# Product with V and the turning of o on four column strips of 32; the first spread of q ahead of a normalisation

## The diff under test

Both products get four column strips of 32 stationary columns in place of two of 64, with the same streams: twice as many matmuls, each on half the columns. At the start the spread of q of tile 0 goes ahead of the normalisation of tiles 1 to 3 on VectorE, and on TensorE the turning of these three tiles goes behind the first scores.

```diff
@@ weigh @@
                 for n in range(PAIRS):
-                    for par in range(2):
-                        r4, j = n // 2, 2 * (n % 2) + par
-                        last = mm(pv_ps[par * S:(par + 1) * S, n, :, :], p_t[:, r4, j * S:(j + 1) * S],
+                    for strip in range(Q4):
+                        r4, j = n // 2, 2 * (n % 2) + strip // 2
+                        c = j * S + strip % 2 * QR
+                        last = mm(pv_ps[strip * QR:(strip + 1) * QR, n, :, :], p_t[:, r4, c:c + QR],
                                   v2[:, t, Q4 * r4 + j, :, :], start=True, stop=True)
@@ turn_o @@
                 for b in range(2):
-                    for par in range(2):
-                        last = mm(a_ps[par * S:(par + 1) * S, b * S:(b + 1) * S], o_sb[:, b, :],
+                    for strip in range(Q4):
+                        par, low = strip // 2, strip % 2
+                        last = mm(a_ps[strip * QR:(strip + 1) * QR, b * S:(b + 1) * S], o_sb[:, b, low * QR:(low + 1) * QR],
                                   ident[:, par * S:(par + 1) * S], start=True, stop=True)
@@ TensorE, the start @@
             project_v(t_ps[:, 1, :], 0, GT).then_inc(v_done, 1)
-            turn_xn(t_ps[:, 2, :], 1, GT)
 
             for t in range(TILES):
                 w, o, x = t - LAG_PV, t - LAG_PROJ, t - LAG_TURN
                 scores(t)
                 if t == 0:
+                    turn_xn(t_ps[:, 2, :], 1, GT)
                     pe.wait_ge(xt_out, 2)
-                    pe.wait_ge(spread_done, 1)
                     project_q(b_ps[:, 0:3 * P], 1, GT)
@@ VectorE, the start @@
             measure(1, GT, 2)
-            normalise(1, GT, 2)
             dve.wait_ge(early_in, 16)
             dve.wait_ge(q_done, 1)
             spread(b_ps[:, 0:P], 0)
+            normalise(1, GT, 2)
             dve.wait_ge(x_in[2], 16)
             measure(GT, 2 * GT, 3)
```

## The computation

```python
# xattn, on _layernorm(x) and ctx
q, k, v = q_tokens @ Wq.T, kv_tokens @ Wk.T, kv_tokens @ Wv.T     # each split in 16 heads
attn = softmax(einsum('bhqd,bhkd->bhqk', q, k) * scale)
out = einsum('bhqk,bhkd->bhqd', attn, v)                          # the product with V
x = x + out.transpose(0, 2, 1, 3).reshape(B, T_q, 128) @ Wo.T
# ffn, on _layernorm(x)
expert_idx = argmax(x @ Wr); p_max = max(softmax(x @ Wr))
x = x + p_max * (gelu(x @ W1[e] + b1[e]) @ W2[e] + b2[e])         # e = expert_idx
```

## The kernel as it stood

| what | us |
|---|---|
| median of three runs | 174.21 |
| profiled execution, its own time | 173.94 |
| its span in the profile | 172.2 |
| TensorE busy, multiplying / loading weights | 143.2 / 118.6 |
| VectorE / ScalarE / GpSimd busy | 100.5 / 75.6 / 63.6 |
| 48 to 97 us (attention loop): TensorE / VectorE / ScalarE busy | 46.77 / 27.95 / 22.24 of 49 |
| product with V, whole run: multiplying / loading weights | 17.9 / 16.7 |

### Its profile

The page is one execution under the profiler, slowest core; times in us unless marked ns, Lnnn a source line. Parts: engine busy times, 40 slices in busy tenths (PEclk is TensorE's granted clock), DMA queues, the critical chain, the costliest instruction groups (busy, mean ns, idle before and its releaser), DMA issues.

```text
span 172.2 us, 5773 instructions
## 1 busy us (share of the span) xinstructions
PE 143.2 (83%) x2261; PEld 118.6 (69%) x2261; DVE 100.5 (58%) x368; ACT 75.6 (44%) x200; POOL 63.6 (37%) x97
## 2 busy tenths in 40 slices
PE   6678779999999999999999755618999999999910
PEld 2346658886877778878787642107999999999810
DVE  5497637674535743377576456841576767777510
ACT  2445523652465335633343314003667766767600
POOL 5320502451910005703744244600154444544650
PEclk9999999999999999999999965765999999999995
DMA  4999999999992011200111000133441110001100
GB/s 129 284 304 416 437 427 372 352 356 347 313 311 79 4 17 26 71 20 4 35 37 34 1 16 16 59 82 90 121 111 28 31 33 19 29 15 41 33 3 0
DMA packets 19083, 21.97 MB, mean 128 GB/s; under 512 B 2598, under 2 KB 17449, under 8 KB 18800
## 3 DMA queue, kind: packets, MB, share of 16 engines
q1 hardware_dynamic: 7376, 10.11, 17.8%
q10 hardware_dynamic: 10432, 9.36, 17.3%
q0 software_dynamic: 1248, 2.14, 4.0%
HBM read 8.71 MB, written 11.31 MB: 116 GB/s over the span
## 4 chain that ended last, share of the span: by engine, by line
PE 72%; DVE 6%; issue 6%; DMA 5%; ACT 5%; POOL 2%; ACTq 0%; SPq 0%; POOLq 0%; DVEq 0%
PE s_ps L544 14%; PE t_ps L553 12%; PE s_ps L358 10%; PE b_ps L392 9%; PE t_ps L369 4%; PE b_ps L417 4%; PE t_ps L379 4%; PE a_ps L401 4%; DMA rows<-in_x 3%; ACT k L589 2%; PE a_ps L408 2%; PE s_ps L287 2%; PE s_ps L282 2%; PE s_ps L299 2%; PE t_ps L536 1%
## 5 line engine op out<-in xcount | busy, mean ns | idle before, releaser
L1003 POOL DMA_INDIRECT out_x<-res,to_row x23 | 22.4, 974 | 33.6 <-DVE to_row L861 30.9
L718 DVE TENSOR_REDUCE m_pad<-s_ps 128x16 f32<-128x1024 f32 x16 | 19.6, 1225 | 18.1 <-PE s_ps L358 17.9
L544 PE MATMUL s_ps<-xf_t,w_now 128*128 128x128 f32 x184 | 26.2, 288 | 1.5 <-DVE w_now L869 0.8
L673 ACT ACTIVATE hid_t<-s_ps,w_now 128x128 f32<-128x128 f32 x92 | 26.2, 374 | 0.5 <-PE s_ps L544 0.5
L544 PEld LDWEIGHTS s_ps<-xf_t,w_now 128*128 128x128 f32 x184 | 23.7, 202 | 2.7 <-ACT xf_t L665 1.8
L553 PE MATMUL t_ps<-w,hid_t 128*128 x184 | 24.4, 276 | 0.4 <-ACT hid_t L673 0.4
L553 PEld LDWEIGHTS t_ps<-w,hid_t 128*128 128x128 f32 x184 | 22.4, 192 | 0.6 <-issue 0.6
L987 POOL DMA_INDIRECT x_sorted<-rows,dest x16 | 16.0, 1002 | 13.9 <-DVE rows L773 9.0
L650 ACT ACTIVATE p_t<-t_ps 128x1024 f32<-128x1024 f32 x16 | 16.4, 1025 | 10.0 <-PE t_ps L379 9.9
L392 PE MATMUL b_ps<-v,p_t 128*64 128x18 f32 x512 | 17.9, 211 | 3.0 <-issue 2.5
L869 DVE COPY w_now<-w 128x516 f32 x23 | 10.5, 456 | 16.5 <-ACT hid_t L673 15.2
(11 more groups left out here) (123 smaller groups left out, 218.1 us busy)
## 6 DMA issues: line engine op xcount, KB each, us to landing
x_sorted<-still ACTq DMA_DIRECT2D x1, 8512.0 KB, 45.5
w<-in_w SPq DMA_DIRECT2D x1, 2064.0 KB, 18.6
w<-in_w SPq DMA_DIRECT2D x1, 2048.0 KB, 23.3
v<-q_diag SPq DMA_DIRECT2D x1, 1728.0 KB, 12.1
gathered<-x_sorted SPq DMA_DIRECT2D x23, 66.5 KB, 1.9
kv_in<-in_kv_in SPq DMA_DIRECT2D x1, 576.0 KB, 9.5
rows<-in_x SPq DMA_DIRECT2D x1, 512.0 KB, 10.5
b<-in_b SPq DMA_DIRECT2D x1, 512.0 KB, 12.8
```

What stands on the lines that cost most here:

```text
L544: last = mm(s_ps[:, k, c * P:(c + 1) * P], w1_now[:, k, c * P:(c + 1) * P], xf_t[:, k, :], start=True, stop=True)
L673: last = go(hid_t[:, k, c * P:(c + 1) * P], s_ps[:, k, c * P:(c + 1) * P], ACT.Gelu, bias=w1_now[:, k, F + c:F + c + 1])
L718: v.reduce_max(m_pad[:, :].rearrange("p (r u) -> p r u", r=Q4)[:, :, 0:Q4], s_ps[:, :, :].rearrange("p h (y u k) -> p (h y) u k", y=2, k=S ...
L1003: g_.indirect_dma_start(out=a["out"], out_offset=bass.IndirectOffsetOnAxis(ap=to_row[:, j:j + 1].bitcast(u32), axis=0), in_=res[:, j % NG, ...
```

## On the chip

The edit cost 5.5% of the run time.

The changed kernel takes 183.99 us (median of four runs) against 174.24 us before: a ratio of 1.0551, 95% interval 1.0526 to 1.0576. The change is slower by some 9.7 us, where 4.8 us less were forecast. Its profiled execution took 183.89 us, with a span of 182.1 us.

A forecast was written before the change was run, and what follows sets the result against it. TensorE was taken to set the time in the attention loop, its product with V bound by weight loads. 4.5 us from that product and 0.3 us from the start sum to 4.8 us less: 169.4 us, range 167.0 to 173.6 us.

The forecast's parts named there:

- The product with V: Attention loop, TensorE: four strips load side by side, 0.60 us instead of 0.90, 4.5 us less over some 15 rounds.
- The 16 ns a record: Product with V: pace of record starts, seen in the product with pick, that may bind; 64 records would need 1.0 us.
- The turning of o: Attention loop, TensorE: each strip has the same four streams of 64 columns, so its 0.38 us stays.
- The start: Ahead of the first maximum: first spread fits into VectorE's 0.98 us wait; up to 0.6 us freed, 0.3 us counted.
- The way to the other side: Product with V: 28 ns a record whatever its width, 1.8 us for 64, time 188 us; slower given 0.09.

## Looking back

### Why the prediction was wrong

**The product with V: right in size.** The prediction read from loads of 64 and 128 columns (138 and 187 ns) that two column strips load side by side, and put the product with V on four strips at 0.60 us instead of 0.90. In rounds at full clock that no stall broke, its piece of the chain took 0.58 to 0.74 us, where it took 0.90 to 1.11 before. With light DMA traffic seven rounds on four strips took 36.74 us and on two strips 38.81 us, 0.30 us less in each, which is the forecast amount. The Trainium skill, "TensorEngine Tiling (Array Packing)", section Key Properties, says that different tiles can execute weight loads and matmuls in parallel; this case's trace agrees: on four strips loads that are recorded with 110 ns on average start 9 ns apart (64 records in 0.55 to 0.58 us, counting from the first start to the last), where on two strips records started 28 to 29 ns apart. The 16 ns a record at which the prediction feared that the starts would bind did not bind. But the recorded loads did not halve with their columns, as the prediction had reckoned (110 ns against 138), and what sets the 9 ns, the loads or the starts, was not tested.

**The turning of o: right.** It was forecast to stay at 0.38 us, and takes 0.36.

**The delivery of the instructions: the step that failed.** The sum has no term for it. The prediction asked how fast TensorE can start records, and took the answer from a place where it had its instructions at hand. It never asked how fast they arrive. The change adds 80 instructions to a round (64 in the product, 16 in the turning of o, each record with its weight load), and the program of TensorE arrives by DMA, one packet for 256 instructions, in the same stretch in which the buffer of sorted rows is cleared, the weights of the experts are loaded and the DMA engines are full (shares of 1.0 and more, 314 to 389 GB/s, up to 49 us). There TensorE got 126 to 128 records in 5.8 to 7.0 us, 19.8 in a microsecond on average (633 in 31.97 us), whatever it could have executed. The kernel before lived just below that pace without showing it. Its windows behind its one long stall (stretch, us, TensorE busy and records, granted clock, DMA share, GB/s):

```profile
28.39:40.65 12.26, 11.54 (x252) 1.00 1.09 355
40.65:48.00 7.35, 7.34 (x135) 1.00 1.05 324
```

It used 20.6 and 18.4 records in a microsecond, nearly all of it busy. With four strips and light traffic TensorE used 29.7 (1,092 in 36.74 us) without one stall of note. So under the early traffic a round with more instructions took longer, though its work was shorter.

**The main cause, with its number.** In the changed kernel TensorE stood still for 11.76 us between 20 and 55 us in waits that no engine explains, against 2.55 us before. That is 9.2 us more, and the two spans differ by 9.9; six shorter products should have given 1.8 us back in that stretch, while the lower clock behind the first stall took about as much (an estimate: 0.24 of 6.99 us). Four things show that these are waits for the program: each of the six ends 1.2 to 1.5 us behind the landing of a packet of 256 instructions; they come 252 to 256 instructions apart and four of the six stand in the middle of products that the change didn't touch; with the clearing cut to a quarter and the expert loads moved behind 65 us, those between 23 and 55 us vanished and one of 2.87 us came up at 79.44 us beside the moved loads; and with 16-bit exponentials and values, which need half as many instructions for the product with V on the same four strips, 6.15 us were left under the full traffic, and the kernel took 0.9797 of the time before (0.9717 to 0.9877). A packet's own transfer took 0.9 to 1.1 us in that stretch, so what the traffic lengthens comes ahead of it. How long a packet waits in its queue stays open, as the trace doesn't show when it was asked for.

The Trainium skill, "Runtime: NRT & Kernel Launch", section Instruction fetch mechanics, says that instructions are refilled in blocks of 16 KiB, 256 instructions, through a DMA queue of the engine, and calls the cost of crossing a block mostly hidden. The trace agrees with the block (five packets more, of 16,384 bytes each, for 1,279 instructions more). That the cost is hidden does not hold here with the DMA engines full, and without traffic only up to a pace: at a DMA share of 0.03 TensorE used 29.7 records in a microsecond without a stall of note, but in the kernel with four strips from round 8 on it used 44 in a microsecond for 2.84 us at a share of 0.06, and then stood still for 0.99 us.

**What a stall leaves behind.** Behind the first stall the granted clock averaged 0.76 from 23.10 to 30.09 us. Timeline of TensorE in the changed kernel, behind that stall and one round later:

```profile
24.70 0.65 PE L403 MATMUL a_ps<-early,o_sb 128*32 128x64 f32 x16
25.13 1.06 PE L393 MATMUL b_ps<-v,p_t 128*32 128x18 f32 x64
...
31.81 0.43 PE L403 MATMUL a_ps<-early,o_sb 128*32 128x64 f32 x16
32.16 0.73 PE L393 MATMUL b_ps<-v,p_t 128*32 128x18 f32 x64
```

The same product took 1.06 us instead of 0.73. The clock was granted at half, the 1.2 GHz level, from 24.41 to 27.82 us. Not every stall was followed by this: behind the one of 2.83 us at 33.20 us it stayed at 1.00, the 2.4 GHz level. With four strips and the lighter traffic it was at half for 6.8 us behind the stall of 2.87 us. So a stall can cost more than its own length; what decides it was not tested.

**The start: small, as a different wait took over.** The prediction counted 0.3 us for the spread ahead of the normalisation and named the load of x that could eat the rest. With the start alone changed the ratio was 0.9971 (0.9903 to 1.004), no difference that can be measured. In a kernel with this start the first scores came at 8.16 us instead of 9.49, but the load of x landed at 9.29 us, and the first maximum began at 10.68 us instead of 10.79. In the profiled execution of the change itself the first scores came later, at 9.99 us: two products of k ahead of them took 1.92 us where they took 1.02 before; why was not settled.

**The way to the other side: right sign, wrong reason.** The strongest way to a slower kernel was put at a fixed 28 ns a record and 188 us. Records did not cost 28 ns; the kernel was slower because they arrived late.

**What stays open.** Four strips from round 8 on alone gave 0.9965 (0.9919 to 1.0012), not the 1.5 to 3 us that the nine shorter products should bring beside the unchanged rest. Its trace shows 2.25 us of stalls in these rounds. Three of them (0.99, 0.41 and 0.51 us) end 1.3 to 1.5 us behind a packet of instructions and are of the same kind as the early ones; the fourth (0.34 us) has its like in the kernel before. From the eighth scores to the sixteenth that kernel took 42.64 us, where the kernel before took 41.56 and the full change 40.09. In that stretch stand only two of the three late packets, 1.40 us, so most of its missing time was not settled.

### What to carry to other kernels

A change that splits matmuls into more of them has a price in instructions: count the instructions of a round and the pace at which the engine uses them, and compare it with the stretches in which the trace shows waits named "issue" beside full DMA engines. If the kernel before already has a few of these, some hundred instructions apart, and each ends a microsecond or two behind a packet on the queue of instructions (1.2 to 1.6 us here), it lives at the pace of delivery, and what helped here was fewer instructions or less traffic at that time. Moving bulk transfers away kept the 0.3 us a round in the stretch that became quiet, but beside the moved loads more was lost, and the kernel stayed slower than before (1.0206). Halving the records of the product with 16-bit operands brought it below (0.9797), where the accuracy allows it.

### What the runs showed of the hardware that was not expected

- TensorE's instructions came in packets of 256, and with the DMA engines full one packet landed every 5.7 to 6.8 us in the changed kernel, so TensorE got about 20 records with their weight loads in a microsecond. With a DMA share of 0.03 it used 29.7 in a microsecond without a stall of over 0.25 us; at 44 in a microsecond it stood still even at a share of 0.06.
- A wait for instructions has a mark in the trace: each of the six in the changed kernel ended 1.2 to 1.5 us behind the landing of a packet on the queue of instructions.
- The first stall came at the same instruction, behind 25 of 32 records of one product with pick, in the changed kernel (20.27 us, 2.85 us long) and in the one with lighter traffic (20.07 us, 2.85 us long), in which the early transfers were just ending.
- Four column strips of 32 streamed 18 columns at one record every 9 ns, each with its own weight load; two strips of 64 took 28 to 29 ns.
